# Attention of a transformer block: half of the causal masks moved from matrix multiplies to GpSimd, with new order tables

## The chip, the cores and the metric

The kernel runs on one core of one Trainium2 chip. The core has TensorE (PE), VectorE (DVE), ScalarE (ACT), GpSimd (POOL) and SyncE (SP), each with its own queue that is worked off in order; they meet at semaphores. The metric is the device time of one execution, the median of three runs: 694.96 us (691.34 to 695.16) before the change.

## The reference

Input: 16 sequences of 256 tokens with 128 features. Four layers follow each other, each on a layer norm of its input and added to it:

```
x = x + attn_a(layernorm(x))     # one head of 128, no mask
x = x + ffn(layernorm(x))        # 8 experts of 512, top 2, capacity 320
x = x + attn_b(layernorm(x))     # 16 heads of 8, causal
x = x + ffn(layernorm(x))        # the same experts again
```

The change is in `attn_b`:

```
Q, K, V = (split_heads(x @ w, 16) for w in (qw, kw, vw))
score = einsum('bhqd,bhkd->bhqk', Q, K) / sqrt(128) - 1e10 * (1 - tril)
attn = einsum('bhqk,bhkd->bhqd', softmax(score), V)
y = merge_heads(attn) @ ow
```

so a weight above the diagonal is exactly zero.

## The kernel before, in words

Every engine runs one program of three stages. The first is `attn_a` and the first expert layer, up to about 293 us of the span. The middle stage is `attn_b`, 293 to 555 us; beside it run the layer norms, the routing of tokens to experts and the scatter of tokens into the expert buffers for the second expert layer. The last stage is that layer.

**Units.** The middle stage goes through 16 batches (sequences); a batch has two halves of 8 heads, so there are 32 units. A unit is named by (batch modulo 2, half); the four units (0,0), (0,1), (1,0), (1,1) repeat and make a cycle of two batches. What each engine does in a unit, and in which order, is written out in five tables, `ON_PE`, `ON_ACT`, `ON_DVE`, `ON_POOL` and `ON_SP` (L64 to L94); `unit_of` (L386) walks through a table's words. A word that is left out at the ends of the loop (`due`) is skipped.

**The words.**
- `q` on PE (`by_query`): scores of one head of the *next* batch's unit, queries in partitions, two matmuls of 128 and 256 columns into one of two score banks.
- `m` on DVE (`maxima`, L1190): adds the causal constant and takes each query's maximum, two instructions for each `q`. The bank of a `q` is free again when its `m` is done.
- `m_split` (DVE), `m_turn` (PE, ACT, then a DMA by SP): turn the maxima into three more rows of the stack `qs`, so that the next scores come out with the maximum taken off.
- `k` on PE (`by_key`): scores of one head, keys in partitions: a matmul of 256 columns (first 128 keys), one of 128 columns (last 128 keys, later queries only), and behind each one a matmul of 128 columns that adds `later` (minus 1e30 above the diagonal) to the diagonal block, L1439 and L1441.
- `e` on ACT (`exps`, L802): exponentials of two heads (a pair) from PSUM into `px`. A unit has 8 `k` and 4 `e`; PSUM has room for two pairs.
- `pv_new` and `pv_old` on PE (L1389): weights times values for four heads each. `pv_new` takes the unit's heads 0 to 3; `pv_old` takes heads 4 to 7 of the unit before. ACT copies each out (L791).
- `t_tile0`, `t_tile1`, `t_turn`, `t_out`: divide by the sums, transpose, and multiply with `ow`. 
- `f_...`: layer norm, projection and storing of Q and K for a batch two or three ahead. On POOL `f_res` (L914) and `f_low` (L917) split Q and K into bf16 parts, `f_newton` (seven small instructions, L414 to L424) ends the layer norm; ACT's `f_mid` stands between `f_res` and `f_low`, `f_norm` behind `f_newton`, PE's `f_turn` behind `f_norm`. `f_store` (SP) writes the parts to memory and `stacks` (SP) reads them back as `qs` and `ks`.
- `r_...`: layer norm and routing for the second expert layer, once in a cycle; `r_newton` is on POOL, `r_slots` on DVE ends with the slots `sidx`.
- `scatter` and `late` on POOL (L862): eight indirect DMAs in a cycle, each for 128 tokens; the first waits for `sidx`.

Words that need one of two shared PSUM banks take them in turn (`Shared`, L187), so that each waits until the one before the last is read out.

Of the kernel before, what the change touches and what calls it, by code (L numbers as in the profile page):

```python
# [68 lines left out]
}  # L69
ON_ACT = {  # L70
    (0, 0): ("f_qk pv_old m_turn t_tile0 f_rsqrt e f_mid t_tile1 e e pv_new t_turn e f_norm"),
    (0, 1): ("t_out f_v f_turn r_rsqrt m_turn e pv_old e r_norm r_norm2 e pv_new r_turn e"),
    (1, 0): ("f_qk r_logits r_shift e e r_exp f_mid pv_old m_turn f_rsqrt t_tile0 e t_tile1 e pv_new t_turn f_norm"),
    (1, 1): ("e r_count pv_old f_v e t_out m_turn pv_new f_turn e e"),
}
ON_DVE = {
# [1409 lines left out]
```

## Time and profile before

| | |
|---|---|
| time, median of three runs | 694.96 us |
| time of the profiled execution | 694.4 us |
| its span (first to last instruction) | 692.6 us |
| middle stage | 293 to 555 us |
| busy in the span: PE, DVE, ACT, POOL | 534.6, 392.9, 343.6, 320.3 us |
| mean granted clock of TensorE | 0.886 of 2.4 GHz |

Busy time is a union of the instructions of an engine; matmuls are pipelined, so the time that one takes of PE is read from start to start and not from its duration. A row of the timeline gives start, duration, engine, line, operation and tiles; in brackets how long the engine stood idle before it, and what ended that. All matmuls have the line of a helper, L1219, transposes L1216; they are told apart by their tiles.

### The profile page before, as it was taken

What the parts mean: (1) busy time and instruction counts of PE and PEld (TensorE: products, weight loads), DVE (VectorE), ACT (ScalarE), POOL (GpSimd) and SP (SyncE); (2) the same over time, 40 slices, a digit from 0 to 9 for tenths busy, and PEclk for the clock granted to TensorE, in tenths of its full rate; (3) what the DMA queues carried; (4) which work ended last, traced back from release to release, by engine and by line L of the source; (5) the groups of instructions that cost most, each with busy time, mean ns of one, the idle gap of its engine ahead of it and who ended that gap; (6) DMA issues with size and microseconds to landing.
All of it is one profiled execution on the core that took longest, in us unless ns stands there. A gap on an engine that the chain in (4) does not pass through costs nothing.

```text
span 692.6 us, 14376 instructions
## 1 busy us (share of the span) xinstructions
PE 534.6 (77%) x4784; PEld 402.2 (58%) x4784; DVE 392.9 (57%) x2324; ACT 343.6 (50%) x785; POOL 320.3 (46%) x408
## 2 busy tenths in 40 slices
PE   4888786239999404789999999999999940799980
PEld 3756654127877302367676867676777620488770
DVE  4768856204334103778898888898989411233430
ACT  5878864102222004177878787878786720222210
POOL 2225557620488850123263636262625134038787
PEclk9999996559999855599999999999999965699996
DMA  4881112021984332333344444343433010336433
GB/s 111 194 263 58 45 52 64 17 62 52 216 168 38 35 57 76 108 102 111 108 135 121 140 129 134 108 126 119 122 95 98 13 46 13 86 64 105 68 38 34
DMA packets 68165, 64.61 MB, mean 93 GB/s; under 512 B 8632, under 2 KB 57393, under 8 KB 68092
## 3 DMA queue, kind: packets, MB, share of 16 engines
q1 hardware_dynamic: 51672, 49.85, 25.1%
q0 software_dynamic: 16336, 13.55, 12.5%
q8 instruction: 39, 0.64, 0.4%
q14 instruction: 34, 0.28, 0.1%
q10 hardware_dynamic: 84, 0.29, 0.1%
HBM read 35.86 MB, written 30.99 MB: 97 GB/s over the span
## 4 chain that ended last, share of the span: by engine, by line
PE 39%; POOL 16%; issue 16%; DVE 13%; DMA 8%; ACT 6%; SPq 2%; POOLq 0%; DVEq 0%; ACTq 0%
PE PS L1219 34%; POOL out L884 7%; PE PS L1216 5%; POOL xbuf L862 5%; DMA qs<-qk_parts 3%; DVE junk L1190 2%; DMA qk_parts<-parts 2%; ACT xn L631 2%; DMA acc<-ye,nums 2%; DVE bn L951 1%; SPq L563 1%; DVE nmx L1041 1%; DMA xbuf<-xr,sidx 1%; POOL acc L884 1%; DMA xe<-xbuf 1%
## 5 line engine op out<-in xcount | busy, mean ns | idle before, releaser
L862 POOL DMA_INDIRECT xbuf<-xr,sidx x128 | 125.8, 983 | 123.2 <-DVE sidx L1021 90.2
L1190 DVE CUSTOM_DVE_ANT_0 junk<-PS,causal 128x128 bf16<-128x128 f32 (+1 forms) x512 | 152.6, 353 | 31.3 <-PE PS L1219 29.0
L802 ACT ACTIVATE px<-PS 128x768 f32<-128x768 f32 x128 | 102.0, 804 | 11.7 <-PE PS L1219 10.7
L1219 PE MATMUL PS<-qs,ks 75*128 75x256 bf16 (+1 forms) x512 | 96.7, 248 | 0.4 <-ACT px L802 0.3
L1219 PE MATMUL PS<-ks,qs 72*128 72x128 bf16 (+1 forms) x512 | 84.5, 255 | 9.1 <-DVE mx L1190 4.5
L1219 PE MATMUL PS<-xeT,w_sb 128*128 128x320 f32 x256 | 81.4, 468 | 4.6 <-issue 2.7
L1219 PE MATMUL PS<-later,ident_b 128*128 128x128 bf16 x512 | 84.5, 220 | 0.0
L884 POOL DMA_INDIRECT acc<-ye,nums x40 | 62.1, 1554 | 47.5 <-DVE nums L1102 28.4
L884 POOL DMA_INDIRECT out<-ye,nums x40 | 61.9, 1548 | 43.0 <-DVE nums L1102 29.3
L1219 PE MATMUL PS<-w_sb,hT 128*128 128x128 f32 x640 | 76.2, 275 | 3.9 <-DVE ye L1122 3.9
L1219 PEld LDWEIGHTS PS<-w_sb,hT 128*128 128x128 f32 x640 | 74.8, 192 | 6.5 <-DVE ye L1122 4.3
L1219 PEld LDWEIGHTS PS<-xeT,w_sb 128*128 128x128 f32 x256 | 48.1, 202 | 32.4 <-issue 8.6
L914 POOL TENSOR_TENSOR res<-qk_f,parts 128x512 f32<-128x512 f32 x14 | 16.3, 1167 | 97.6 <-ACT parts L772 97.5
L1219 PE MATMUL PS<-px,va 128*32 128x256 f32 (+1 forms) x1024 | 56.2, 332 | 1.3 <-ACT px L802 1.3
L1219 PEld LDWEIGHTS PS<-ks,qs 72*128 72x128 bf16 x512 | 37.6, 99 | 33.7 <-DVE mx L1190 19.8
L1219 PEld LDWEIGHTS PS<-qs,ks 75*128 75x128 bf16 x512 | 50.0, 98 | 11.4 <-issue 2.8
L738 ACT ACTIVATE hT<-PS,b_sb 128x640 f32<-128x640 f32 x32 | 25.4, 795 | 59.2 <-PE PS L1219 59.2
L1216 PE MATMUL PS<-ident,xn 128*128 128x128 f32 x64 | 13.9, 327 | 52.2 <-issue 26.8
L732 ACT ACTIVATE xeT<-PS 128x512 f32<-128x512 f32 x16 | 9.6, 598 | 89.5 <-PE PS L1216 89.5
L1219 PEld LDWEIGHTS PS<-later,ident_b 128*128 128x128 bf16 x512 | 50.4, 98 | 2.5 <-issue 0.3
L1108 DVE TENSOR_SCALAR hT<-PS,b_sb 128x640 f32<-128x640 f32 x32 | 28.2, 881 | 41.0 <-PE PS L1219 41.0
L1118 DVE TENSOR_TENSOR ye<-PS,b_sb 128x512 f32<-128x512 f32 x16 | 11.1, 692 | 67.6 <-PE PS L1219 59.1
(141 smaller groups left out, 986.0 us busy)
## 6 DMA issues: line engine op xcount, KB each, us to landing
qs<-qk_parts SPq DMA_DIRECT2D x96, 96.0 KB
ks<-qk_parts SPq DMA_DIRECT2D x31, 288.0 KB
w_sb<-w SPq DMA_DIRECT2D x24, 256.0 KB, 3.2
qk_parts<-parts SPq DMA_DIRECT2D x32, 192.0 KB, 2.4
xe<-xbuf SPq DMA_DIRECT2D x32, 131.0 KB
xbuf<-fill POOLq DMA_DIRECT2D x2, 1310.0 KB, 15.2
xbuf<-fill SPq DMA_DIRECT2D x2, 1310.0 KB, 12.3
X<-x SPq DMA_DIRECT2D x16, 128.0 KB, 2.2
```

Of the source, the lines that this page charges most:

```text
L631: ins = nc.scalar.activation(dst[:, t0 + t, 0:D], X[:, span(tile + t, 1), :].rearrange("p t d -> p (t d)"), ACT.Identity, bias=nmr[w][:, t ...
L732: nc.scalar.activation(xeT[:, e % 2, 0:4 * P], PS[:, 0, :], ACT.Copy)
L738: nc.scalar.activation(hT[:, e % 2, c, :].rearrange("p (a n) -> p a n", a=2), PS[:, 2:4, 0:CAP], ACT.Relu, bias=b1_sb[:, e * FC + c:e * FC ...
L802: nc.scalar.activation(px[:, n, :, :], PS[:, EXPS + 2 * (n % 2):EXPS + 2 * (n % 2) + 2, 0:SC], ACT.Exp, scale=SCALE).then_inc(e_exp, 1)
L862: nc.gpsimd.indirect_dma_start(out=xbuf[k][s % TOPK], out_offset=bass.IndirectOffsetOnAxis(ap=sidx[:, rp, s:s + 1], axis=0), in_=xr[:, rp, ...
L884: return nc.gpsimd.indirect_dma_start(out=acc[k], out_offset=bass.IndirectOffsetOnAxis(ap=nums[:, n % NB, r:r + 1], axis=0), in_=ye[:, n % ...
L914: nc.gpsimd.tensor_tensor(res[:, :, :], qk_f[:, :, :], parts[:, par, :, 0, :], ALU.subtract).then_inc(c_res, 1)
L1108: nc.vector.tensor_scalar(hT[:, e % 2, c, :].rearrange("p (a n) -> p a n", a=2), PS[:, 4:6, 0:CAP], b1_sb[:, e * FC + c:e * FC + c + 1], 0 ...
L1118: nc.vector.tensor_tensor(y[:, 0:4, :], PS[:, 6, :].rearrange("p (r d) -> p r d", d=D), bias.to_broadcast([P, 4, D]), ALU.add)
L1190: ins = nc.vector.tensor_tensor_reduce(out=junk[:, half, j, c0:c1], in0=PS[:, SCORES + j % 2, c0:c1], in1=causal[:, c0:c1], scale=1.0, sca ...
L1216: return nc.tensor.transpose(dst, src, ident[0:p, 0:p])
L1219: return nc.tensor.matmul(dst, w, x, start=start, stop=stop)
```

## The change

The additive mask matmuls of the first two pairs of heads in every unit are left out. Instead GpSimd goes over the exponentials: a new word `x` sets the upper triangles of one pair's four diagonal blocks in `px` to zero with one `affine_select` over 4 blocks of 128 columns, in place. There are two `x` in a unit, 64 in all. `pv_new`, which reads these heads, now waits for both `x` (`e_cut`) and no longer for the exponentials. The other two pairs, which `pv_old` reads, keep their matmuls. `px` grows from 384 to 512 columns for each head, so that the four blocks are evenly spaced; what is computed of them is the same.

```diff
+CUT = PU // 2
...
-    px = sb("px", [P, PU, 2, SC])
+    px = sb("px", [P, PU, 2, 2 * S])
...
-            nc.scalar.activation(px[:, n, :, :], PS[:, EXPS + 2 * (n % 2):EXPS + 2 * (n % 2) + 2, 0:SC], ACT.Exp,
+            nc.scalar.activation(px[:, n, :, 0:SC], PS[:, EXPS + 2 * (n % 2):EXPS + 2 * (n % 2) + 2, 0:SC], ACT.Exp,
...
+        def cut(b, par, half, i, n):
+
+            pool.wait_ge(e_exp, b * 2 * PU + (half * PU + n + 1))
+            w = px[:, n, :, :].rearrange("p a (t s) -> p (a t) s", t=T)[:, :, 0:P]
+            nc.gpsimd.affine_select(out=w, in_=w, compare_op=ALU.is_ge, fill=no_weight, base=0, pattern=[[0, 2 * T], [1, P]],
+                                    channel_multiplier=-1).then_inc(e_cut, 1)
...
-                pe.wait_ge(e_exp, pairs)
+                if p == "pv_old":
+                    pe.wait_ge(e_exp, pairs)
+                else:
+                    pe.wait_ge(e_cut, (unit + 1) * CUT)
...
-            mm(dst[:, 0:S], k[:, c0:c0 + P], q[:, c0:c0 + S], True, False)
-            mm(dst[:, 0:P], ident_b[:, :], later[:, :], False, True)
-            mm(dst[:, S:SC], k[:, c0 + P:c0 + S], q[:, c0 + P:c0 + S], True, False)
-            ins = mm(dst[:, S:SC], ident_b[:, :], later[:, :], False, True)
+            masked = j // 2 >= CUT
+            mm(dst[:, 0:S], k[:, c0:c0 + P], q[:, c0:c0 + S], True, not masked)
+            if masked:
+                mm(dst[:, 0:P], ident_b[:, :], later[:, :], False, True)
+            ins = mm(dst[:, S:SC], k[:, c0 + P:c0 + S], q[:, c0 + P:c0 + S], True, not masked)
+            if masked:
+                ins = mm(dst[:, S:SC], ident_b[:, :], later[:, :], False, True)
```

All five tables are written anew. The rows of unit (0,0) of `ON_PE` and `ON_POOL`:

```diff
-    (0, 0): ("f_qk k q pv_old q m_turn k q k k q t_tile0 q t_tile1 k k q k q pv_new t_turn q k"),
+    (0, 0): ("k k f_qk q q k k pv_old q q m_turn q t_tile0 t_tile1 k q q k t_turn k q pv_new k"),
...
-    (0, 0): ("late f_qk pv_old f_res m_turn t_tile0 late t_tile1 pv_new t_turn f_newton f_low late late"),
+    (0, 0): ("f_qk late f_res pv_old x x f_low m_turn t_tile0 t_tile1 late f_newton late t_turn pv_new late"),
```

On POOL, before, from the scatters at the end of unit (1,1) through unit (0,0) (`xbuf` is the scatter, `res` is `f_res`, `ve` to `nmr` is `f_newton`, `parts` is `f_low`):

```order
L862 DMA xbuf<-xr,sidx 2560x131 x5
L914 TENSOR_TENSOR res<-qk_f,parts 128x512
L862 DMA xbuf<-xr,sidx 2560x131
L414 TENSOR_SCALAR ve<-mv 128x2
L415 TENSOR_SCALAR nmean<-mv 128x2
L416 TENSOR_TENSOR nt_0<-y_0 128x2
L418 TENSOR_TENSOR nt_0<-ve,nt_0 128x2
L420 TENSOR_SCALAR nt_0<-nt_0 128x2
L422 TENSOR_TENSOR rstd<-nt_0,y_0 128x2
L424 TENSOR_TENSOR nmr<-nmean,rstd 128x2
L917 TENSOR_TENSOR parts<-res,parts 128x2x256
L862 DMA xbuf<-xr,sidx 2560x131 x2
```

The changed kernel on POOL, from the start of unit (1,1) to the same place in unit (0,0):

```order
L934 AFFINE_SELECT px<-px 128x4x128 x2
L863 DMA xbuf<-xr,sidx 2560x131 x5
L915 TENSOR_TENSOR res<-qk_f,parts 128x512
L934 AFFINE_SELECT px<-px 128x4x128 x2
L918 TENSOR_TENSOR parts<-res,parts 128x2x256
L863 DMA xbuf<-xr,sidx 2560x131
L415 TENSOR_SCALAR ve<-mv 128x2
```

Two `x` stand ahead of the scatters and two between `f_res` and `f_low`; `f_low` moves ahead of the sixth scatter and of `f_newton`. After `f_newton` come the last two scatters, the seven instructions of `r_newton`, and the two `x` of unit (0,1).

On DVE, before, in unit (1,0) (`rsm` to `vidx` choose the experts, `orec` and `ao` are the two `t_tile`; `rm` and `sh`, which are `r_shift`, came two `m` earlier):

```order
L989 TENSOR_REDUCE rsm<-ex 128x4
L991 MAX vmax<-ex 128x8 x4
L995 RECIPROCAL rrs<-rsm 128x4
L997 MAX_INDEX vidx<-vmax,ex 128x8 x4
L1167 RECIPROCAL orec<-PS 128x16
L1169 TENSOR_TENSOR ao<-PS,orec 128x16x8
```

The changed kernel on DVE, in the same unit:

```order
L1200 ISA junk,mx<-PS,causal 128x256
L1200 ISA mx 128x1
L994 TENSOR_REDUCE rm<-PS 128x4
L996 TENSOR_TENSOR sh<-PS,rm 128x32
L1177 RECIPROCAL orec<-PS 128x16
L1179 TENSOR_TENSOR ao<-PS,orec 128x16x8
L999 TENSOR_REDUCE rsm<-ex 128x4
L1001 MAX vmax<-ex 128x8 x4
```

`r_shift` and the choice of experts move behind the unit's last `m` and stand on both sides of `t_tile1`, for which PE's `t_turn` waits.

## Rows read from the trace of the kernel before

**Rows 1.** Windows: us, each engine's busy us (instructions), granted clock, DMA share, GB/s.

```profile
293.40:314.62 21.22, 18.84 (x228) 13.41 (x227) 15.44 (x102) 15.97 (x31) 6.22 (x17) 1.00 0.31 95
314.62:347.53 32.91, 32.58 (x389) 24.25 (x386) 28.19 (x189) 27.10 (x60) 8.79 (x25) 1.00 0.39 115
347.53:381.42 33.89, 32.88 (x402) 24.66 (x400) 29.27 (x198) 27.16 (x60) 16.83 (x33) 1.00 0.44 128
517.02:554.00 36.98, 35.12 (x456) 25.80 (x453) 25.75 (x171) 25.20 (x51) 12.05 (x18) 1.00 0.19 57
```

**Rows 2.** Windows again, the stretch ahead of the middle stage.

```profile
271.00:293.00 22.00, 12.74 (x59) 5.93 (x60) 14.45 (x93) 3.68 (x11) 1.11 (x1) 0.53 0.42 126
```

**Rows 3.** Timeline of PE, units (1,1) to (1,0): start, duration, tiles, count.

```profile
337.58 0.60 PE L1216 MATMUL PS<-ident,xr 128*128 128x128 f32 x4
338.14 0.34 PE L1219 MATMUL PS<-ks,qs 72*128 72x128 bf16 x2
...
342.13 0.28 PE L1219 MATMUL PS<-qs,ks 75*128 75x256 bf16 x1
342.25 0.22 PE L1219 MATMUL PS<-later,ident_b 128*128 128x128 bf16 x1
342.31 0.22 PE L1219 MATMUL PS<-qs,ks 75*128 75x128 bf16 x1
342.43 0.49 PE L1219 MATMUL PS<-ks,qs 72*128 72x128 bf16 x4
342.76 0.27 PE L1219 MATMUL PS<-qs,ks 75*128 75x256 bf16 x1
...
343.14 0.88 PE L1219 MATMUL PS<-px,va 128*32 128x256 f32 x16
```

**Rows 4.** Timeline of POOL, units (1,1) to (0,1) of one cycle.

```profile
351.24 1.09 POOL L862 DMA_INDIRECT xbuf<-xr,sidx  x1 [4.04 <-DVE sidx L1021]
...
357.46 1.19 POOL L914 TENSOR_TENSOR res<-qk_f,parts 128x512 f32<-128x512 f32 x1
358.82 0.99 POOL L862 DMA_INDIRECT xbuf<-xr,sidx  x1 [0.17 <-issue]
359.89 0.22 POOL L414 TENSOR_SCALAR ve<-mv 128x2 f32<-128x2 f32 x1
...
361.62 1.17 POOL L917 TENSOR_TENSOR parts<-res,parts 128x512 bf16<-128x512 f32 x1
...
366.55 0.24 POOL L414 TENSOR_SCALAR ve<-mv 128x4 f32<-128x4 f32 x1 [1.31 <-ACT y L625]
...
368.18 0.20 POOL L424 TENSOR_TENSOR nmr<-nmean,rstd 128x4 f32<-128x4 f32 x1
```

**Rows 5.** Waits of the middle stage: us in total, times, longest.

```profile
PE PS L1219 <- DMA qs<-qk_parts: 2.4, 5, 0.8
```

**Rows 6.** Timeline of POOL at the kernel's start, making constants.

```profile
1.94 0.41 POOL L829 MEMSET causal<- 128x384 f32 x1
...
3.25 0.29 POOL L836 TENSOR_SCALAR_AFFINE_SELECT later<-later 128x128 bf16<-128x128 bf16 x1
3.50 0.53 POOL L839 TENSOR_SCALAR_AFFINE_SELECT causal<-causal 128x128 f32<-128x128 f32 x2
```

**Rows 7.** One line of POOL in the middle stage: ns min/median/max.

```profile
L914 POOL TENSOR_TENSOR res<-qk_f,parts x13: 1156/1160/1190, 308.4 to 510.6; 128x512 f32<-128x512 f32 x13
```

**Rows 8.** Timeline of DVE, unit (1,0).

```profile
342.27 0.19 DVE L984 TENSOR_REDUCE rm<-PS 128x4 f32<-128x32 f32 x1
342.49 0.19 DVE L986 TENSOR_TENSOR sh<-PS,rm 128x32 f32<-128x32 f32 x1
342.80 0.29 DVE L1190 CUSTOM_DVE_ANT_0 junk<-PS,causal 128x128 bf16<-128x128 f32 x1
...
343.36 0.29 DVE L1190 CUSTOM_DVE_ANT_0 junk<-PS,causal 128x128 bf16<-128x128 f32 x1
```

**Rows 9.** Groups by line and shape, middle stage: busy us, mean ns, idle before.

```profile
L802 ACT ACTIVATE px<-PS 128x768 f32<-128x768 f32 x116 | 92.5, 804 | 10.4 <-PE PS L1219 9.7
...
L791 ACT ACTIVATE oT<-PS 128x256 f32<-128x256 f32 x58 | 22.0, 379 | 21.2 <-PE PS L1219 20.5
```

More of the change, by code:

```diff
@@ L64 @@
 ON_PE = {
[4 rows of a table removed]
[4 rows of a table added]
 }
 ON_ACT = {
[L71 to L74, printed above, removed]
+    (0, 0): ("e f_qk e pv_old f_mid m_turn t_tile0 t_tile1 f_rsqrt t_turn e e pv_new f_norm"),
@@ L75 @@
+    (0, 1): ("t_out f_v r_rsqrt e e f_turn pv_old m_turn r_norm r_norm2 e pv_new r_turn e"),
+    (1, 0): ("f_qk e r_logits f_mid pv_old e m_turn t_tile0 f_rsqrt r_shift t_tile1 e r_exp e t_turn f_norm pv_new"),
+    (1, 1): ("f_v e r_count e pv_old t_out m_turn pv_new f_turn e e"),
 }
 ON_DVE = {
[3 rows of a table removed]
-             "r_onehot pv_new t_turn m m"),
-    (1, 1): ("r_count m pv_old r_slots m_split f_v m t_out m_turn pv_new m m m m m m f_turn"),
[3 rows of a table added]
+             "r_choose2 r_onehot pv_new"),
+    (1, 1): ("m m_split f_v r_count pv_old r_slots t_out m m_turn pv_new m m m m m m f_turn"),
@@ L82 @@
 }
 ON_POOL = {
-    (0, 0): ("late f_qk pv_old f_res m_turn t_tile0 late t_tile1 pv_new t_turn f_newton f_low late late"),
-    (0, 1): ("t_out f_v f_turn m_turn pv_old pv_new r_newton r_turn"),
-    (1, 0): ("f_qk f_res f_low r_logits r_shift f_newton pv_old m_turn t_tile0 t_tile1 pv_new t_turn"),
-    (1, 1): ("r_count pv_old f_v t_out scatter scatter m_turn scatter scatter pv_new f_turn"),
+    (0, 0): ("f_qk late f_res pv_old x x f_low m_turn t_tile0 t_tile1 late f_newton late t_turn pv_new late"),
@@ L88 @@
+    (0, 1): ("r_newton x t_out f_v f_turn pv_old x m_turn pv_new r_turn"),
+    (1, 0): ("f_qk f_res x r_logits pv_old m_turn t_tile0 f_low r_shift x f_newton t_tile1 t_turn pv_new"),
+    (1, 1): ("x x scatter scatter scatter f_v r_count pv_old t_out scatter m_turn pv_new f_turn"),
 }
 ON_SP = {
-    (0, 0): ("f_qk pv_old stacks m_turn t_tile0 t_tile1 pv_new t_turn f_store x_load"),
-    (0, 1): ("t_out f_v t_store stacks f_turn m_turn pv_old pv_new r_turn"),
-    (1, 0): ("f_qk stacks r_logits r_shift pv_old m_turn t_tile0 t_tile1 f_store pv_new t_turn x_load"),
@@ L93 @@
-    (1, 1): ("r_count pv_old f_v stacks t_out m_turn pv_new f_turn t_store"),
+    (0, 0): ("f_qk stacks pv_old m_turn t_tile0 f_store t_tile1 t_turn pv_new x_load"),
+    (0, 1): ("t_out stacks f_v f_turn t_store pv_old m_turn pv_new r_turn"),
+    (1, 0): ("stacks f_qk r_logits pv_old m_turn t_tile0 r_shift t_tile1 t_turn f_store pv_new x_load"),
+    (1, 1): ("stacks f_v r_count pv_old t_out t_store m_turn pv_new f_turn"),
 }
@@ L311, in emit @@
     n_parts, mx_ld = sem("n_parts"), sems("mx_ld", 4)
-    e_full, e_exp = sem("e_full"), sem("e_exp")
+    e_full, e_exp, e_cut = sem("e_full"), sem("e_exp"), sem("e_cut")
     sp_held, dve_held, pool_held, pe_held = (sem(n) for n in ("sp_held", "dve_held", "pool_held", "pe_held"))
@@ L927, in _ @@
         before_units(nothing, piece)
+        def cut(b, par, half, i, n):
[3 more added lines that the diff above has]
+                                    channel_multiplier=-1).then_inc(e_cut, 1)
+        no_weight = pool.to_reg(0.0)
         def batch(b, par, i):
             for half in range(2):
-                unit_of(ON_POOL, b, par, half, i, {}, piece)
+                unit_of(ON_POOL, b, par, half, i, {"x": cut}, piece)
         batches_of_c(batch)
```

12 rows, old and new, of tables (ON_DVE, ON_PE) are left out of this document.

## The prediction, made before the changed kernel ran

> **What bounds the kernel now.** I read the busy times by window first, cut at the point where unit (1,1) starts, so that a window is one cycle of four units. From 347.53 to 517.02 us there are five such cycles, 33.90 us each in the mean. In the first, PE is busy for 32.88 of 33.89 us, DVE for 29.27, ACT for 27.16, POOL for 16.83 [rows 1]. So PE bounds the middle stage, with about 1 us of gaps in a cycle, and DVE is not far behind. The largest single wait of PE that a transfer ends is small: 2.4 us in five waits for the stacked queries [rows 5].
>
> Second I read POOL's timeline through one cycle. It sits idle for 4.04 us until `sidx` is there, and from then on, 351.24, it works off one long run: five scatters, `f_res` at 357.46, a sixth scatter, `f_newton` from 359.89, `f_low` at 361.62, two scatters, and after 1.31 us of idleness `r_newton`, which ends at 368.38 (368.18 + 0.20) [rows 4]. That is 17.14 us, 15.83 of it work. POOL is half idle over a cycle, but this run is a chain: `f_low` leads to the store and load of later queries and keys, `f_newton` to `f_norm` on ACT and `f_turn` on PE, `r_newton` to the routing.
>
> **What it takes away.** A `k` with its masks takes 0.30 us of PE, from start to start (342.13 to 342.43); two `q`, which have the same columns without masks, take 0.33 (342.43 to 342.76); one mask matmul alone takes 0.06 (342.25 to 342.31) [rows 3]. So a pair of masks is 0.12 to 0.135, I take 0.13. Four `k` in a unit lose them: 0.52 us in a unit, 2.1 in a cycle, 16.6 in 32 units. If PE stayed the bound without a new gap, a cycle would be 31.8 us.
>
> **What one `x` costs.** No row shows it at 512 columns. From below: 128 columns take 0.29 us, and setting 384 columns to a constant takes 0.41, so 0.70. From above: `f_res`, a subtraction of two inputs over 512 columns, takes 1.16 [rows 6, 7]. Selects in a row start 0.25 apart (3.25 to 3.50), so four times 128 columns would be 1.00 with the fixed part paid four times. I take 0.90, since the nearest row is the same instruction. `f_res` takes 1156 to 1190 ns all through the stage while DVE is 86% busy, so I add nothing for sharing with DVE. The eight `x` of a cycle are 7.2 us on POOL, which has the idle time for them; what counts is where they stand.
>
> The Trainium skill (GPSIMD Engine Reference, Performance pitfalls for Q7 kernels) gives loops that compare and select 2.03 cycles an element, and 1.03 where they are unrolled by two; with the 1.2 GHz of its section Specifications 512 columns would be an estimated 0.87 or 0.44 us. The rows speak for the slower figure: 0.25 us for 128 columns is 1.95 ns each. By the two figures the loop worked out next would be 34.3 or 31.7 us.
>
> **Where they stand.** In (1,1) two `x` stand ahead of the scatters. The first `e` of that unit ends about 2.1 us into it (two `k`, `f_v` and a `q` on PE are some 1 us, then ACT's 0.80 [rows 9] and a copy), so the second `x` ends at 3.9 to 4.0, and with a gap like the 0.17 us ahead of the scatter at 358.82 [rows 4] the run starts at 4.2. Before, it started 3.71 us into the unit (351.24 less 347.53). `r_slots` moves back on DVE too, but `sidx` then still comes by about 3.3. In the run itself stand four more `x`: two between `f_res` and `f_low`, two behind `r_newton` for `pv_new` of (0,1). The 1.31 us of idleness goes, since `r_newton` no longer waits for ACT. So the run is 15.83 + 3.6 = 19.4 us. Within it `f_low` comes some 0.5 us earlier (behind two `x`, 1.8, and no longer behind a scatter and `f_newton`, 2.8 from 358.82 to 361.62, on a run that starts 0.5 later), so the stacks are no worse off; `f_newton` comes about 3 us later and delays `f_norm` and `f_turn`.
>
> **The loop that results.** After the run PE has `pv_new` (0.88) and `r_turn` (0.60), 1.5 us [rows 3]. Then comes unit (1,0): from 338.14 to 347.53 it took 9.39 us [rows 1, 3]. It loses 0.52 of masks, but `r_shift` (0.41, 342.27 to 342.68 [rows 8]) now stands on DVE between the last `m` and `t_tile1`, ahead of which PE cannot do `t_turn`; I give that 0.5 and keep 9.4. Then 4.2 until the next run starts. Sum: 19.4 + 1.5 + 9.4 + 4.2 = 34.5 us, against 33.90. **POOL's queue takes over as the bound** of the cycles with scatters, and PE waits at `f_turn`, `pv_new` of (0,1) and behind ACT's `f_mid`. Five cycles times 0.6 are +3.0 us.
>
> The stretches without a full run, 293.40 to 347.53 and 517.02 to 554.00 [rows 1], hold some 11.5 units and would lose 6.0 us of masks. Against that stand new waits of the tables. In (0,0) and (1,1) `q` follows `q` closely while DVE is not ahead, and an `m` takes 0.56 (342.80 to 343.36 [rows 8]) where a `q` takes 0.165: 0.4 each. In (0,1) `f_v` takes the bank of `pv_new`, which ACT now reads out only behind the last `e` of (0,0), whose `k` is behind `pv_new` on PE: 0.80 + 0.38 [rows 9] less the `t_out` between, 0.7. With the 0.5 of `t_turn` that is 2.0 in a cycle, 0.5 in a unit. The two cancel, and I take 0. Last in the stage, `scatter` and `late` run on past PE's end and are not made shorter.
>
> On SP the words move too: `stacks` comes before `t_store` in (0,1) and before `f_qk` in (1,0); both wait for transfers whose time does not change. `pv_new`'s wait for `e_cut` in (1,1) is met at 4.0 where PE comes by at about 4.1; queued behind it are `f_turn` and all later `q`. The wider `px` changes no instruction's size. The first and last stages are the same code.
>
> The sum is made against the profiled execution, 694.4 us (span 692.6 and 1.8 around it); the median is 694.96. 694.4 + 3.0 + 0 gives **697 us**.
>
> **Rivals.**
> 1. *PE stays the bound and the gaps stay at 1 us.* Then the full 16.6 us come off: 678; with half of it eaten by the waits, 686. For it: PE is the busiest engine by 3.6 us in a cycle, and `f_low` may come earlier. Against it: DVE would be 29.27 of 31.8 us busy, and the run on POOL alone ends 23.6 us after the start of (1,1). A cheap `x` is not enough: at 0.70 the loop is 34.5 - 6 x 0.20 = 33.3, which is 691 us. Chance 0.26.
> 2. *`x` costs what a pass with two inputs costs.* Six `x` in a cycle lie in the loop (two ahead of the run, four in it), so each 0.1 us adds 0.6. At 1.16 the cycle is 36.1, and five cycles bring +11: 705 us, more if `pv_new` of (1,1) waits too. Slower by over 1% (702) begins at 34.5 + 0.9, `x` at 1.05 us. For it: 1.00 by the spacing of the selects, and four blocks with a base of their own in one instruction; against it: one input only. Waits of PE on DVE that I sized too small end here too. Chance 0.26.
> 3. *TensorE's clock falls in the new gaps.* The granted clock is 1.00 (2.4 GHz) in every window of the stage, also where PE is busy for only 18.84 of 21.22 us [rows 1]; it is 0.53 (near 1.2 GHz) where PE is busy for 12.74 of 22 us [rows 2]. My gaps are 1 us and less, near the first case. A unit at the lower level would cost up to 8 us more; one such unit gives 705. Chance 0.03. The Trainium skill (TensorE: Matmul & The Clock Gate, Why this matters for your kernels) advises against idle gaps between bursts of matmuls for this reason, which speaks against any change that lets PE wait; the first window bears out that the gaps here are too short for it.
>
> **Chances and range.** The forecast, a cycle between 33.0 and 35.4 us, has 0.45 and spans 690 to 702 us. A measurement of this kernel can tell about 1% (7 us) from no change. Rival 1 is faster by more than that, rivals 2 and 3 are slower: faster 0.26, within 1% 0.45, slower 0.29. The range goes from 684, which leaves out the better half of rival 1, to 708, which leaves out the worst of rival 2 and of rival 3: some 0.1 on each side.
>
> **What would show it.** In the new profile `affine_select` on `px` should take 0.8 to 1.0 us; POOL should be busy without a gap from the first scatter in (1,1) to the second `x` of (0,1), about 19.4 us; cycles with scatters should be 34 to 35 us from one start of (1,1) to the next; PE should be 2.1 us less busy in a cycle and wait for ACT, DVE and POOL instead. If POOL has gaps in that run, or if cycles are 32 us, rival 1 was right; if `x` takes over 1.05 us, rival 2. I would be wrong altogether if `sidx` came much earlier or later than 3.3 us into (1,1), as all else hangs on the start of the run.

## The result and the profile after

The changed kernel takes **706.87 us** (median of four runs, 705.88 to 707.86); beside it the kernel before took 694.9 (691.34 to 695.16). The ratio is 1.016, with an interval of 1.012 to 1.0205: slower by over 1%. The forecast was 697 us, with a range of 684 to 708; so the time lies at the range's upper edge, and in the outcome "slower", which had a chance of 0.29 against 0.45 for "within 1%". Some runs of a kernel are slower than its others, at a lower granted clock; the ratios below leave these out, and one profile, that of no_mask_old, is of such a run.

The page of the changed kernel, busy us of each engine (before: 534.6, 392.9, 343.6, 320.3):

```profile
PE 528.8 (75%) x4528; PEld 392.0 (56%) x4528; DVE 402.5 (57%) x2324; ACT 342.2 (49%) x785; POOL 358.7 (51%) x472
```

PE is less busy by 5.8 us and the span is longer by 12.2 (704.8 against 692.6): PE waits more. DVE has 9.6 us more, although the diff gives it no work. Both are followed up below.

Windows of the changed kernel, cut like [rows 1]: stretch, its length, busy us (instructions) of PE, PEld, DVE, ACT and POOL, granted clock, DMA share, GB/s. The first is at the start of the stage, where the first exponentials come; the second and third are cycles from one start of (1,1) to the next, the fourth is the end of the stage.

```profile
286.90:296.90 10.00, 9.89 (x62) 6.17 (x60) 7.91 (x53) 4.80 (x9) 4.88 (x11) 0.50 0.22 69
...
384.99:420.20 35.21, 32.00 (x372) 23.07 (x368) 30.60 (x199) 27.00 (x60) 21.58 (x41) 1.00 0.41 122
420.20:455.90 35.70, 32.08 (x373) 23.11 (x370) 30.67 (x200) 27.06 (x61) 21.55 (x41) 1.00 0.40 118
530.00:566.00 36.00, 32.67 (x366) 22.88 (x367) 24.55 (x157) 21.71 (x44) 15.58 (x25) 0.91 0.15 44
```

Against the first full cycle of [rows 1] (33.89 us, PE 32.88, DVE 29.27, POOL 16.83) PE has 32 matmuls fewer in a cycle but its gaps are 3.2 us instead of 1.0. I measure cycles by one DVE instruction that comes once in each (`wpos`, in `r_slots`): the five cycles last 36.48, 35.24, 35.65, 35.87 and 35.29 us, mean **35.71, against 33.90 before**. That is 9.1 of the 12.2 us. Another 4.1 lie between the first maximum and the first `wpos` (74.3 us against 70.2), 1.0 between the end of the fifth cycle and the last exponentials; ahead of the stage and behind it the changed kernel is 2.0 shorter.

POOL's timeline of the changed kernel through one cycle, to be laid beside [rows 4] (start, duration, line, tiles; in brackets idle time before and what ended it):

```profile
387.18 1.33 POOL L934 TENSOR_SCALAR_AFFINE_SELECT px<-px 128x512 f32<-128x512 f32 x2 [3.46 <-ACT px L803]
389.76 1.07 POOL L863 DMA_INDIRECT xbuf<-xr,sidx  x1 [1.25 <-DVE sidx L1031]
...
395.95 1.19 POOL L915 TENSOR_TENSOR res<-qk_f,parts 128x512 f32<-128x512 f32 x1
397.06 1.24 POOL L934 TENSOR_SCALAR_AFFINE_SELECT px<-px 128x512 f32<-128x512 f32 x2
398.25 1.16 POOL L918 TENSOR_TENSOR parts<-res,parts 128x512 bf16<-128x512 f32 x1
...
404.26 0.97 POOL L863 DMA_INDIRECT xbuf<-xr,sidx  x1 [0.30 <-issue]
...
407.07 1.22 POOL L934 TENSOR_SCALAR_AFFINE_SELECT px<-px 128x512 f32<-128x512 f32 x2
```

The run without gaps is there: from 389.76 to 408.29, 18.5 us. Behind its last scatter (404.26) ACT waits, which before the change it did not: `r_norm` writes `xr`, the scatters read it, and `xr` has one buffer. The timeline of ACT:

```profile
408.18 1.65 ACT L632 ACTIVATE xr<-X,nmr,rstd 128x128 f32<-128x128 f32 x4 [0.80 <-DMA xbuf<-xr,sidx]
```

The waits from 349 to 530 us, the five cycles of the changed kernel: us in total, times, longest.

```profile
PEld PS L1229 <- DVE mx L1200: 17.4, 40, 0.9
...
ACT xr L632 <- DMA xbuf<-xr,sidx: 5.8, 5, 1.5
PEld PS L1229 <- ACT oT L792: 4.3, 5, 0.9
PEld PS L1226 <- ACT xr L632: 4.1, 5, 1.1
...
PEld PS L1226 <- DVE ao L1179: 1.9, 5, 0.4
```

The kernel before has none of the last four. Its wait for maxima in the same stretch, which holds 5.3 of its cycles (7.4 us in five of them):

```profile
PEld PS L1219 <- DVE mx L1190: 7.8, 21, 0.9
```

Its wait of PE for `qs` [rows 5] is gone in the changed kernel.

PEld is the load of a matmul's fixed operand; it waits first, and its waits are the fuller count, because a matmul's modelled end covers small gaps (a mask matmul's row lasts 0.22 us where the next one starts 0.06 later [rows 3]). PE waits above all for maxima: a `q` stands at a bank whose `m` is not done.

### The profile page after: what moved, and what is told of

Its sections match the earlier page's. It is cut to its first block, busy times and chain, and to the rows that moved or that the text cites. A ratio compares the mean times of both kernels' runs of the same rounds, so it can differ in the third digit from the quotient of the medians.

```text
span 704.8 us, 13928 instructions
## 1 busy us (share of the span) xinstructions
PE 528.8 (75%) x4528; PEld 392.0 (56%) x4528; DVE 402.5 (57%) x2324; ACT 342.2 (49%) x785; POOL 358.7 (51%) x472
## 4 chain that ended last, share of the span: by engine, by line
PE 34%; DVE 18%; issue 16%; POOL 16%; DMA 8%; ACT 6%; SPq 1%; POOLq 0%; DVEq 0%; ACTq 0%
PE PS L1229 29%; POOL xbuf L863 7%; PE PS L1226 5%; POOL out L885 5%; DVE junk L1200 4%; DMA xbuf<-xr,sidx 4%; ACT xr L632 2%; ACT xn L632 2%; DMA acc<-ye,nums 2%; DVE mp L1158 2%; DVE nmx L1051 1%; DVE bn L961 1%; POOL res L915 1%; POOL parts L918 1%; DMA qs<-qk_parts 1%
## 5 line engine op out<-in xcount | busy, mean ns | idle before, releaser
L1229 PE MATMUL PS<-ks,qs 72*128 72x128 bf16 (+1 forms) x512 | 82.2, 260 | 15.0 <-DVE mx L1200 11.3
L1229 PE MATMUL PS<-qs,ks 75*128 75x256 bf16 (+1 forms) x512 | 81.4, 251 | 1.6 <-DMA qs<-mpT 1.1
L1229 PE MATMUL PS<-w_sb,hT 128*128 128x128 f32 x640 | 77.8, 279 | 3.9 <-DVE ye L1132 3.9
L1229 PEld LDWEIGHTS PS<-w_sb,hT 128*128 128x128 f32 x640 | 76.4, 195 | 6.5 <-DVE ye L1132 4.3
L1229 PEld LDWEIGHTS PS<-ks,qs 72*128 72x128 bf16 x512 | 38.7, 100 | 46.3 <-DVE mx L1200 33.9
L934 POOL TENSOR_SCALAR_AFFINE_SELECT px<-px 128x512 f32<-128x512 f32 x64 | 40.0, 636 | 42.3 <-ACT px L803 41.7
L1229 PEld LDWEIGHTS PS<-qs,ks 75*128 75x128 bf16 x512 | 47.5, 99 | 11.3 <-issue 5.1
L961 DVE BATCH_NORM_STATS2 bn<-X 128x6 f32<-128x128 f32 x128 | 29.1, 279 | 24.9 <-DMA X<-acc 19.4
```

The costliest lines, as they stand in the source:

```text
L934: nc.gpsimd.affine_select(out=w, in_=w, compare_op=ALU.is_ge, fill=no_weight, base=0, pattern=[[0, 2 * T], [1, P]], channel_multiplier=-1) ...
L961: ins = nc.vector.bn_stats(bn[w][:, t0 + t, :], X[:, span(tile + t, 1), :].rearrange("p t d -> p (t d)"))
L1229: return nc.tensor.matmul(dst, w, x, start=start, stop=stop)
```

## The experiments

Twelve kernels were run. The table gives the time as a ratio to the kernel before on the same chip (interval), and the mean length of the five cycles in the profiled execution. "Old" and "new" are the order tables; "spread" is told under its experiment.

| kernel | tables | masks of four heads | `x` | ratio | cycle, us |
|---|---|---|---|---|---|
| before | old | matmul | none | 1 | 33.90 |
| no_mask_old | old | left out | none | 1.000 [0.996, 1.005] | 33.2 to 33.9, see there |
| old_tables_x | old | `x` | 8 | 1.037 [1.029, 1.045] | 38.15 |
| after | new | `x` | 8 | 1.016 [1.012, 1.0205] | 35.71 |
| new_tables_masks | new | matmul | none | 1.020 [1.012, 1.0285] | 35.78 |
| thin_x | new | `x`, thin | 8 | 1.020 [1.010, 1.029] | 35.03 |
| split_moved | new, `m_split` moved | `x` | 8 | 1.012 [1.003, 1.020] | 35.55 |
| waits_mended | new, 3 words moved | `x` | 8 | 1.021 [1.014, 1.028] | 35.30 |
| after_spread | new, spread | `x` | 8 | 1.0205 [1.013, 1.028] | 34.92 |
| before_spread | old, spread | matmul | none | **0.995 [0.991, 0.999]** | 33.23 |
| no_mask_spread | old, spread | left out | none | 0.987 [0.981, 0.994] | 32.09 |
| old_x_spread | old, spread | `x` | 8 | 1.000 [0.996, 1.004] | 33.82 |
| spread_x10 | old, spread | `x` in (1,0) | 2 | **0.993 [0.990, 0.997]** | 32.86 |
| spread_x_slack | old, spread, but one more scatter in (1,1) | `x`, other pairs | 8 | 1.001 [0.997, 1.005] | 33.66 |

Where two intervals overlap, as those of the six kernels on the new tables do, the ratios do not order them; there only the cycles and waits of one profile each are compared, and differences of a few tenths of a us are no more than that. Waits are read from 349 to 530 us in every kernel; the shorter the cycles, the more of them this stretch holds (5.1 of the changed kernel, 5.6 of no_mask_spread).

**new_tables_masks: the new order alone.** The changed kernel with all masks by matmul and without `x`.

```diff
-CUT = PU // 2
+CUT = 0
...
-    (0, 0): ("f_qk late f_res pv_old x x f_low m_turn ...
+    (0, 0): ("f_qk late f_res pv_old f_low m_turn ...
```

> All masks by matmuls as before, no x at all, pv_new waits for the exponentials; the five tables are the new ones (without the words x). T: the tables' waits stay and PE has 2.1 us more in a cycle, 705 to 712 us. Q: the run on POOL is 2.6 us shorter, its start earlier by up to 0.6; a cycle is 33 to 34 us, 693 to 698 us. P: the 0.64 us of m_split in (1,1) go, the 1.13 us in (1,0), met by f_res, stay: 1.5 to 3 us less than the changed kernel from that alone.

Measured: as slow as the changed kernel, as theory T said; cycle 35.78 against 35.71. Its wait for maxima:

```profile
PEld PS L1229 <- DVE mx L1200: 16.1, 40, 0.9
```

So the slowdown comes with the order of the words and not with `x`: without any `x`, PE's loads wait 16.1 us for maxima in five cycles, 8.7 more than before, 1.7 in a cycle, where the cycle is 1.9 longer. (`f_v`'s wait for ACT's copy `oT`, 4.3 us, is new too; old waits, such as 2.9 of the 3.5 us for `qs`, go.) The waits for maxima are new above all in (0,0), 0.8 us in a cycle where the kernel before has none; in (1,0) they are 1.2 instead of 0.7, in (1,1) 0.6 instead of 0.2. The wider `px`, which this kernel has too, is no likely cause: old_x_spread has it on the old tables, at a ratio of 1.000. Moving four heads' masks to POOL, which was to bring 2.1 us, changes the cycle by less than 0.1 on these tables.

**old_tables_x: `x` alone, in the old order.**

```diff
-    (0, 1): ("t_out f_v f_turn m_turn pv_old pv_new r_newton r_turn"),
+    (0, 1): ("t_out f_v f_turn m_turn pv_old r_newton x x pv_new r_turn"),
...
-    (1, 1): ("r_count pv_old f_v t_out scatter scatter m_turn scatter scatter pv_new f_turn"),
+    (1, 1): ("r_count pv_old f_v x t_out scatter x scatter m_turn scatter scatter pv_new f_turn"),
```

> The first two pairs masked by GpSimd as in the change, but all five order tables those of before; only the words x are put into POOL's table where its queue has room ((1,1): one ahead of the first scatter and one behind it; (0,0): both between f_res and f_low, with f_low ahead of f_newton; (0,1): behind r_newton; (1,0): between f_res and f_low). Theory T (the new tables' waits lose it: DVE late for q, f_v behind the last e, t_turn behind r_shift): PE keeps the gapless order, a cycle is 32 to 32.5 us, 681 to 688 us. Theory Q (POOL's queue with x in it is the bound, whatever the tables): the run from the first scatter to the second x of (0,1) is 17.1 + 4 x 0.64 - 1.3 = 18.4 us here too, cycles 33.9 to 35, 695 to 702 us. Theory P (DVE stands still while POOL is in an elementwise instruction): nothing by itself; m_split stands elsewhere, so its last instruction should take 0.18 us again.

Measured: 1.037, the slowest of all, and outside both theories. Two of its waits and one window:

```profile
ACT xr L632 <- DMA xbuf<-xr,sidx: 17.5, 5, 4.1
PEld PS L1229 <- POOL px L934: 16.5, 15, 1.8
```
```profile
350.00:389.00 39.00, 34.23 (x372) 23.89 (x368) 29.19 (x198) 27.29 (x60) 21.85 (x41) 0.91 0.40 111
```

`x` behind scatters makes `pv_new` wait in three units of a cycle, and the last scatter lands 3.5 us too late for `r_norm`. The granted clock falls too, 0.91 over the window. So the new tables are not simply worse: with `x` in a queue full of scatters they do better than the old ones with `x` at these places. How much of the difference is the clock stays open.

**thin_x: the length of `x`.** Each `x` treats 2 columns of each block instead of 128, so most of the triangle is left in.

```diff
-[:, :, 0:P]
+[:, :, 0:2]
-pattern=[[0, 2 * T], [1, P]]
+pattern=[[0, 2 * T], [1, 2]]
```

> The changed kernel with x cut to 2 of 128 columns in each block, so that nearly all of the mask of these heads is left out; waits and places of x are the same, its time on POOL should fall from 0.64 to about 0.1 to 0.2 us. Q: the run on POOL is 1.8 to 2 us shorter and starts up to 0.9 earlier, cycles 33 to 34 us, 692 to 698 us. T: the waits stay, within 2 us of the changed kernel, 704 to 708 us. P: m_split in (1,1) takes 0.18 instead of 0.64 us, in (1,0) still 1.13: 1.5 to 3 us less, 703 to 705 us.

Measured: cycle 35.03, 0.7 below the changed kernel, but above theory Q's 33 to 34; the ratio doesn't show it. T is nearer. The line `x` in both kernels, ns min/median/max, first the changed kernel, then this one:

```profile
L934 POOL TENSOR_SCALAR_AFFINE_SELECT px<-px x64: 628/635/655, 292.6 to 563.8; 128x512 f32<-128x512 f32 x64
```
```profile
L934 POOL TENSOR_SCALAR_AFFINE_SELECT px<-px x64: 199/205/236, 300.2 to 565.3; 128x8 f32<-128x8 f32 x64
```

From the two, an `x` is about 0.20 us fixed and 0.85 ns a column ((635 - 205) / 504). 3.4 us of POOL's work less in a cycle give 0.7; together with new_tables_masks this makes a small balance on the new tables, from one profile each: taking the masks off PE, with the thin `x` in their place, is worth 0.75 us in a cycle (35.78 to 35.03), and the full `x` costs 0.7 (35.03 to 35.71).

**split_moved: the stall of DVE.** All of DVE's additional time is in one instruction, the last of `m_split`. Before and after, ns min/median/max:

```profile
L1148 DVE SCALAR_TENSOR_TENSOR mp<-mr,mp x32: 174/175/187, 283.6 to 540.5; 128x16 bf16<-128x16 f32 x32
```
```profile
L1158 DVE SCALAR_TENSOR_TENSOR mp<-mr,mp x32: 174/177/1134, 282.4 to 554.0; 128x16 bf16<-128x16 f32 x32
```

In five cycles of the changed kernel its mean is 532 ns, against 176. One such case, DVE and POOL:

```profile
378.07 1.13 DVE L1158 SCALAR_TENSOR_TENSOR mp<-mr,mp 128x16 bf16<-128x16 f32 x1
```
```profile
378.01 1.16 POOL L915 TENSOR_TENSOR res<-qk_f,parts 128x512 f32<-128x512 f32 x1 [5.59 <-ACT parts L773]
```

It starts just behind POOL's `f_res` and ends with it. The new tables put `m_split` of (1,0) and (1,1) where `f_res` and `x` run. The experiment moves it ahead of them:

```diff
-    (1, 0): ("f_stats m m f_qk m m_split m r_logits ...
+    (1, 0): ("f_stats m m m_split f_qk m m r_logits ...
-    (1, 1): ("m m_split f_v ...
+    (1, 1): ("m_split m f_v ...
```

> The changed kernel with m_split one m earlier on DVE in units (1,0) and (1,1), nothing else: its last instruction then should not meet f_res or x on POOL. P: the instruction takes 0.18 us in all 30 places (504 ns in the mean before), 9.8 us of DVE's time go, 1 to 1.4 us of a cycle, 698 to 702 us. Q: the start of the run follows sidx and x, which come at most 0.5 us earlier: 703 to 706 us. T: no change or a little slower, since m comes later behind m_split: 705 to 710 us.

Measured: its mean is back at 175 ns, and the cycle at 35.55 is only 0.16 shorter. One of the five cycles had a granted clock of 0.95; the other four are 0.4 shorter than those of the changed kernel (35.12 against 35.51). The stall is real and costs at most that, well below the 1 to 1.4 us of theory P; the ratio does not tell the two kernels apart.

**waits_mended: three waits that the forecast named.** In (1,0) `r_shift` goes behind `t_tile1` on all engines; in (0,0) ACT's `f_mid` goes behind `m_turn`, and `pv_new` ahead of the last `e`.

```diff
...
-    (0, 0): ("e f_qk e pv_old f_mid m_turn t_tile0 t_tile1 f_rsqrt t_turn e e pv_new f_norm"),
+    (0, 0): ("e f_qk e pv_old m_turn f_mid t_tile0 t_tile1 f_rsqrt t_turn e pv_new e f_norm"),
...
```

> The changed kernel with three waits of its tables taken away by the order alone: ACT reads pv_new out ahead of the last e of (0,0), and m_turn ahead of f_mid there; t_tile1 comes ahead of r_shift on all engines in (1,0). Theory T (the tables' waits lose it): PE no longer waits 0.7 us at f_v, 0.3 at t_tile1 and 0.2 at t_turn; cycles of 34.3 to 34.9 instead of 35.7 us, 5 to 10 us less than the changed kernel. Theory Q (POOL's run, landing of the last scatter, r_norm): cycles stay at 35.3 to 35.8.

Measured: cycle 35.30, 0.4 shorter, at the lower bound of theory Q, and the time not told from the changed kernel's. PE's wait on maxima stays:

```profile
PEld PS L1229 <- DVE mx L1200: 19.2, 41, 0.9
```

The waits that were to go did go: those for `oT` (4.3 us) and `ao` (1.9) are no longer listed. But the wait for maxima grew from 17.4 to 19.2 us, and a wait for `xn` of 4.8 us, which the changed kernel does not have, took the place of most of the rest.

**no_mask_old: the gain alone.** The kernel before without the mask matmuls of the first two pairs and without `x`; so the triangles of these heads are left in.

```diff
+            masked = j // 2 >= CUT
-            mm(dst[:, 0:P], ident_b[:, :], later[:, :], False, True)
+            if masked:
+                mm(dst[:, 0:P], ident_b[:, :], later[:, :], False, True)
```

> The kernel before with its own tables; the mask matmuls of the first two pairs are left out and nothing takes their place (no x), so that these heads are not masked. It asks what the 2.1 us of PE in a cycle are worth when nothing is paid for them. If PE is the bound of the old order: cycles of 31.8 to 32.5 us, 11 to 17 us less than the kernel before. If the run on POOL and the reading back of queries and keys (which the masks do not touch) bound it already: cycles of 33 us and more, 0 to 6 us less.

Measured: 1.000 [0.996, 1.005]. The mask matmuls, some 2 us of PE's work in a cycle, go at no price, and the time does not move. Three cycles and a wait:

```profile
357.95:391.11 33.16, 31.96 (x371) 22.36 (x370) 29.20 (x199) 27.07 (x61) 16.81 (x33) 1.00 0.45 131
391.11:430.02 38.91, 36.34 (x371) 24.77 (x370) 29.27 (x199) 27.26 (x61) 16.76 (x33) 0.87 0.38 115
430.02:463.77 33.75, 31.56 (x371) 22.43 (x370) 29.22 (x200) 27.19 (x61) 16.78 (x33) 1.00 0.40 120
```
```profile
PEld PS L1229 <- DMA qs<-qk_parts: 9.2, 6, 2.4
```

I use only the cycles at full clock: 33.16, 33.75 and 33.93, against 33.90 in the mean. The wait for the stacked queries is 9.2 us where it was 3.5; in the three cycles at full clock alone it is 1.4 us a cycle, against 0.7. PE arrives earlier and waits for the transfer. Its head is POOL's run: scatters, `f_res`, scatter, `f_newton`, `f_low`, then store and load [rows 4, 5]. So already before the change PE shared the bound with this chain; the next two kernels test that. A part of the missing gain may also be the clock: over the runs in the ratio its mean is 0.880, against 0.885 of the kernel before, and no profile shows one of these runs.

**before_spread: the chain shortened.** The kernel before with two `xr` buffers in turn and the scatters spread: fewer ahead of `f_res` and `f_low`, three behind `pv_new` of (0,1), where POOL was idle.

```diff
-    (0, 0): ("late f_qk pv_old f_res m_turn t_tile0 late t_tile1 pv_new t_turn f_newton f_low late late"),
-    (0, 1): ("t_out f_v f_turn m_turn pv_old pv_new r_newton r_turn"),
+    (0, 0): ("f_qk pv_old f_res f_low m_turn t_tile0 t_tile1 f_newton late pv_new t_turn late"),
+    (0, 1): ("t_out f_v f_turn m_turn pv_old r_newton pv_new late late late r_turn"),
...
-    (1, 1): ("r_count pv_old f_v t_out scatter scatter m_turn scatter scatter pv_new f_turn"),
+    (1, 1): ("r_count pv_old f_v t_out scatter scatter m_turn scatter pv_new f_turn"),
...
-                route(p, i - 1, i + (PAIRS - 1), 0, 1)
+                route(p, i - 1, i + (PAIRS - 1), (i - 1) % 2, 1)
```

> The kernel before, masks by matmuls, with a second buffer for the tokens that are scattered (the cycles alternate), so that r_norm need not wait for the last scatter, and with POOL's words moved: three scatters in (1,1), two in (0,0) behind f_low and f_newton, three at the end of (0,1). Theory Q (the run on POOL is a bound): the stall at the start of (1,0) goes, cycles of 33.0 to 33.4 us, 3 to 6 us less than before. Otherwise (PE's own work is the bound): within 2 us of before.

Measured: 0.995 [0.991, 0.999], faster than the changed kernel and, by half a per cent, than the kernel before. One cycle and the wait for `qs`:

```profile
345.60:378.65 33.05, 32.72 (x402) 24.65 (x401) 29.26 (x198) 27.14 (x60) 16.91 (x34) 1.00 0.44 131
```
```profile
PEld PS L1219 <- DMA qs<-qk_parts: 1.0, 2, 0.7
```

PE's gaps in this cycle are 0.3 us instead of 1.0, and the mean cycle falls by 0.7. The chain on POOL was worth 0.7 us in a cycle, as theory Q said, with no change in any engine's work.

**no_mask_spread: the gain with the chain out of the way.** The edit of no_mask_old on before_spread.

> before_spread (the order of before, two xr buffers, the eight scatters spread) without the mask matmuls of the first two pairs and without any x: the triangles of four heads of a half-batch are left in, so part of the causal mask is left out. In before_spread PE is busy for 32.72 of 33.05 us in a cycle, so nothing but PE's own work is left there. Theory S (the masks were worth nothing in the old order only because the run of scatters and the loads behind it took over as the bound): with that relieved the cycle gets shorter by most of the 2.1 us, to 31.0 to 31.8 us, and the time to 0.97 to 0.98 of before. Rival D (another bound stands right behind PE: DVE is busy for 29.3 of 33 us, and the scores' two banks tie each q to an m): the cycle stays at 32.4 us or above and the time at 0.988 to 0.995 of before.

Measured: 0.987 [0.981, 0.994], below rival D's times but with a cycle of 32.09 between the two theories: 1.14 of the 2.1 us are gained. So the masks are worth something, but not much over half of their price. The rest is not a longer wait at the banks of the scores, as rival D had it: in five cycles PE's loads wait 8.8 us for maxima, against 8.3 in before_spread. It lies in small gaps of PE; 0.3 us of it in a cycle is a wait for ACT's exponentials (1.6 us in five cycles) that before_spread does not have, and the others were not taken apart.

**old_x_spread: with `x`, two in each unit.** before_spread with the change, `x` ahead of the run in (1,1), between `f_res` and `f_low` in (0,0) and (1,0), and behind `r_newton` in (0,1).

> The old tables with x (as old_tables_x), with the second buffer and the scatters moved out of the way of f_res, x, f_low and r_newton as in before_spread; both x of (1,1) stand ahead of the scatters. Theory Q (x loses because it queues behind scatters and puts f_ and r_ words off): the waits of pv_new for x fall from 2.5 to 3.3 us in a cycle to under 1, cycles from 38.2 to 32.5 to 33.5 us, 3 to 11 us less than the kernel before. Rival (x costs through pv_new's wait for e and x wherever it stands): cycles stay over 34.5 us.

Measured: 1.000, cycle 33.82, between the theory's 33.5 and the rival's 34.5. `x` eats all that the masks gave, 32.09 to 33.82: in every unit but (1,0) `pv_new` waits for the second `x`, three times in a cycle:

```profile
PEld PS L1229 <- POOL px L934: 7.8, 16, 0.6
```

Still it is 4.3 us a cycle better than old_tables_x, where one `x` of (1,1) stood behind a scatter and `xr` had one buffer; some of that is the clock.

**after_spread: the changed kernel with the chain shortened.** Two buffers, and three of its scatters behind `pv_new` of (0,1).

```diff
-    (0, 0): ("f_qk late f_res pv_old x x f_low m_turn t_tile0 t_tile1 late f_newton late t_turn pv_new late"),
-    (0, 1): ("r_newton x t_out f_v f_turn pv_old x m_turn pv_new r_turn"),
+    (0, 0): ("f_qk f_res pv_old x x f_low m_turn t_tile0 t_tile1 f_newton late t_turn pv_new late"),
+    (0, 1): ("r_newton x t_out f_v f_turn pv_old x m_turn pv_new late late late r_turn"),
...
-    (1, 1): ("x x scatter scatter scatter f_v r_count pv_old t_out scatter m_turn pv_new f_turn"),
+    (1, 1): ("x x scatter scatter scatter f_v r_count pv_old t_out m_turn pv_new f_turn"),
```

> The changed kernel with two xr buffers for the routing in place of one and with three of its eight scatters moved behind pv_new of (0,1). Theory S (what the new tables lose in a cycle is the run of x, scatters and f_newton on POOL and r_norm's wait for the last scatter to land): r_norm's wait, 5.8 us in five cycles, goes, and the cycle falls from 35.7 to 34.3 us or less; the time is 1.00 to 1.007 of before. Theory T (the loss is the new tables' waits of PE on DVE and ACT in every unit, 17.4 us on maxima against 7.8): r_norm's wait goes, but the cycle stays at 35.0 us or above and the time at 1.012 to 1.02 of before.

Measured: 1.0205 and a cycle of 34.92, 0.8 shorter; `r_norm`'s wait is gone and the wait on maxima is what it was:

```profile
PEld PS L1229 <- DVE mx L1200: 17.9, 42, 0.9
```

The cycle falls just short of what theory T gave, and the time lies at its upper end: T is much nearer than S. The run and the landing are worth 0.8 us of a cycle in the profile, which the time does not show; the new tables' waits of PE on DVE stay. On which of the `q` these arise first was not taken apart: no run changed the order of `q` and `m` alone.

**spread_x10: `x` only where POOL is idle and the reader comes late.** before_spread, with two `x` in (1,0) between `f_res` and `f_low`; the other units keep their masks.

```diff
-    (1, 0): ("f_qk f_res f_low r_logits ...
+    (1, 0): ("f_qk f_res x x f_low r_logits ...
...
+CUT = {(1, 0): (0, 1)}
```

> before_spread with the change made in unit (1,0) alone, where POOL is idle between f_res and f_low (1.9 us) and pv_new comes late: two x in a cycle between f_res and f_low, masks by matmul in the three other units. Theory S: four k lose their masks, 0.52 us in a cycle, and no wait comes in: cycle 32.5 to 32.8 us, time 0.988 to 0.993 of before. Rival: the x hold up f_low, or DVE's m_split waits out f_res or x (1 us) and the maxima are late: cycle 33.1 us or more and 0.995 or above.

Measured: 0.993 [0.990, 0.997], 691.1 us beside 698.2, cycle 32.86, just above the theory's 32.8. It is faster than the kernel before and the changed one; against before_spread it is 0.37 us better in a cycle, which the two ratios don't tell apart.

**spread_x_slack: eight `x`, for readers that come late.** Pairs 2 and 3 of (0,0) and (0,1), and all four of (1,0). It differs from before_spread in one thing more: (1,1) has four scatters again and (0,0) one, where before_spread has three and two, so the run ahead of `f_res` is one scatter longer.

```diff
-    (1, 1): ("r_count pv_old f_v t_out scatter scatter m_turn scatter pv_new f_turn"),
+    (1, 1): ("r_count pv_old f_v t_out scatter scatter m_turn scatter scatter pv_new f_turn"),
...
+CUT = {(0, 0): (2, 3), (0, 1): (2, 3), (1, 0): (0, 1, 2, 3)}
```

> before_spread with eight x in a cycle, as many as the change has, but for the pairs whose weights are read late: the last two pairs of (0,0) and of (0,1), which pv_old reads in the next unit, and all four pairs of (1,0). They stand where POOL is idle: behind f_newton's scatter, behind the last scatter, between f_res and f_low and ahead of sidx. Theory S (x costs nothing where POOL is idle and the reader comes late; the change lost by where x and the words stand): 2.1 us of masks go, the cycle is 31.0 to 31.9 us and the time 0.970 to 0.982 of before. Rival D (DVE or the two banks of scores bind right behind PE): 32.4 us or more, 0.988 to 0.995. Rival X (each x still delays a step of the chain on POOL): longer than before_spread, 33.1 us or more.

Measured: 1.001, cycle 33.66, longer than before_spread, as rival X had it. PE hardly waits for `x` itself, but again for maxima (8.3 us in five cycles of before_spread, 14.0 here), and `m_split` again for POOL (380 ns in the mean). Each of its ten long cases in the five cycles starts beside a scatter with an `x` next behind it in POOL's queue, and ends with that scatter; before_spread, too, has ten that start beside a scatter, with no `x` behind it, and they take 174 to 176 ns. The wait for maxima:

```profile
PEld PS L1233 <- DVE mx L1204: 14.3, 38, 1.1
```

What part of the 0.43 us the moved scatter has is not shown. By the cycles, eight `x` on the old tables cost more than the masks they replace in each arrangement tried (38.15 against 33.90, then 33.82 and 33.66 against 33.23), on the new ones as much; two at the one idle place cost less. The ratios of the spread kernels differ by too little to confirm this order.

## Why the prediction was right or wrong

The range held the time and the sign of the middle value was right; the likeliest case, within 1%, was not what came. That the range held is in part luck: its upper part was there for a dear `x`, and `x` was cheap. Of the 9.2 us by which the profiled execution misses the sum, the full cycles make 6.1 (9.1 where 3.0 were forecast) and the stretches around them 5.1 (where 0 was), and 2.0 come off outside the stage. By its steps:

- **The masks' price** holds on PE's timeline: a `k` without masks takes 0.165 us from start to start, with them 0.285 (0.12 less, so 1.9 in a cycle). **Its worth** does not: "2.1 in a cycle" was taken as what PE would gain. In the old order the time does not move, on the new tables it is 0.75 us of a cycle, and 1.14 at best. That PE was busy for 32.88 of 33.89 us [rows 1] did not make it the only bound: the wait for `qs` [rows 5], read as small, was the second bound showing through.
- **What one `x` costs** was mis-sized: 0.90 us, bounds 0.70 to 1.16; measured 0.635, below the lower bound. The failed step is "The rows speak for the slower figure": 0.25 us for 128 columns [rows 6] was divided by its columns, fixed part included; and the lower bound, 0.29 and 0.41, had that part twice. thin_x shows 0.20 us fixed and 0.85 ns a column. With the 1.2 GHz that the Trainium skill gives POOL (GPSIMD Engine Reference, Specifications) 0.85 ns are an estimated 1.02 cycles. So the lower of the two figures quoted in the prediction, 1.03, fits the slope.
- **The run on POOL** came as described, without gaps: it starts 4.8 us into (1,1), not 4.2, and lasts 18.5 us, not 19.4. Cheaper `x` took 1.1 off. The later start is a missed step: "`sidx` then still comes by about 3.3". `r_slots` begins with `wpos` at 387.76, 2.77 us into the unit, against 0.82 before: the `m` ahead of it starts 0.95 later, as it waits for PE's `q`, and `m_split`, which now stands ahead too, takes 1.1, 0.46 of it stall. `sidx` is ready 4.0 in.
- **What follows the run** was missed: not `pv_new`'s `x` but the landing of the last scatter lets `r_norm` start, as `xr` has one buffer. From the run's end to (1,0) it is 2.1 us instead of 1.5 (`r_norm` starts at 408.18, (1,0) at 410.37). (1,0) itself took 9.8, not 9.4.
- **The loop** so comes out as 4.8 + 18.5 + 2.1 + 9.8 = 35.2, where the forecast had 34.5; the five cycles have 35.2 to 36.5. "POOL's queue takes over as the bound" is less than half of it: after_spread takes that bound away, and the cycle falls by 0.8 of 1.8; new_tables_masks, without any `x` in the run but with the masks back on PE, is no faster.
- **The waits of the new tables** were the term that matters most. They were put at 2.0 us in a cycle, but counted only for the stretches without a full run, where they were to cancel with the masks; that is the failed step. In place of zero these stretches cost 4.1 + 1.0 us, and in full cycles the new order alone makes 1.9 (new_tables_masks), run on POOL or not. The places were named rightly. Of the sizes, `f_v` behind `pv_new`'s copy came as forecast (0.68 us, forecast 0.7); `q` behind `m` was sized at 0.4 each in (0,0) and (1,1), and came as 0.8 and 0.4 more, with 0.5 more in (1,0), which the forecast did not have; `t_turn` behind `ao` is 0.4. On the new tables the masks gave nothing back against it.
- **Sharing between DVE and POOL** was costed at nothing because `f_res` was not slower. That looked at the wrong engine: POOL is not slowed, DVE's instruction waits for it. The error cost little (split_moved).
- **The clock** (chance 0.03) fell for part of the stage: it was at the lower level for 6.8 us from 536.0, which makes 0.91 in the last stretch, where [rows 1] has 1.00. In the first stretch PE ran 10 us at 0.50 before it rose, as the windows above show; new_tables_masks, with 0.90 in the same window, takes 75.1 us from its first maximum to its first `wpos` all the same, so the 4.1 us more in this stretch are not the clock's alone. What part is, stays open.
- **Rival 2** gave the right time, 705, by a wrong cause (a dear `x`), except for its last sentence, waits of PE on DVE that were sized too small. **Rival 1** failed by its premise: PE alone was never the bound.

## What to carry to other kernels

An engine that is busy for 97% of a cycle can still share the bound: take its work away for nothing, as no_mask_old does, before anything is paid for the move. When a change brings new order tables, time the tables alone; here they were the whole loss. Work moved to a queue that is half idle belongs where the queue is idle and the reader comes late; here two such places were found, and eight `x` found no arrangement that paid. A second buffer and other places for scatters brought more than the change itself.

## What the runs showed of the hardware

- A DVE instruction with two inputs in SBUF that starts while POOL runs an elementwise instruction ends with POOL's: 176 ns became up to 1134 ns (`mp<-mr,mp` beside `f_res`), and POOL's 1160 ns stayed. In new_tables_masks, without `x`, five of twenty in five cycles are so lengthened, all beside `f_res`. In spread_x_slack ten are lengthened beside a scatter that has an `x` next behind it (368.91 + 0.68 beside 368.58 + 1.03); why, no run shows. DVE's maxima, which read scores from PSUM, were not lengthened. The Trainium skill (SBUF — State Buffer, SBUF: two separate sides) calls the pair of ports that both engines use an exclusive lock: the instruction that starts first has it to its end, and the other is blocked. The trace agrees, with 378.07 + 1.13 beside 378.01 + 1.16.
- `affine_select` in place costs 0.20 us and 0.85 ns a column (205 ns at 8 columns, 635 at 512), about half of what a subtraction of two inputs takes over the same 512 (1160).
- An indirect scatter of 128 tokens holds POOL for 0.97 us, 1.3 from start to start, and ACT, which waits for the last of eight to land, starts 3.9 us after that scatter's start (404.26 to 408.18).
- In old_tables_x the granted clock fell from the upper of its two levels (2.4 GHz) to the lower (1.2 GHz) at 373.5 us, for 6.8 us; in the 10 us before, PE was busy for 7.45 us and its longest wait was 1.7. In the changed kernel it fell at 536.0 us, for 6.8; in the 10 us before, PE was busy for 8.88 us and its longest wait was 0.8. In spread_x_slack a wait of 1.8 us (for `qs`) passed at 1.00. So in these runs the longest wait alone does not tell whether the clock falls.
